# One written-out order of calls per engine, with routing by groups of chunks, in a recurrent block with a mixture of experts

## What was changed

- Routing by group: every four chunks are ranked, get their rows and may be scattered, without waiting for the later groups. Each expert has its own region of rows in DRAM (8320 rows), so that no start depends on the counts of others; a map of 72 entries (`ROW`, `ET`) tells the region row and the expert of each tile.
- The orders of calls are written out for each engine on its own. Chunk 0 of the RWKV block and the shared parts start between the normalisations.
- The statistics of both normalisations use one power on GpSimd of eight columns per chunk; ln/exp on ScalarE for the second is gone.
- The shared expert's chunks 0 to 10 run before the slots, chunks 11 to 15 after them ("late"), with their down projection accumulated straight onto the routed rows. The final sums use one bank.
- wkv: numerator and denominator are `state + q*v` and `state + q` with `q = exp(min(d, 40))`, in place of the tanh form.
- Rows are scaled by the score on GpSimd, all squares are made on ScalarE, and 13 chunks in place of 12 are added into `out` by a DMA.

```diff
-        UU = D2                       -        TR = sb("tr", CHUNK)
+        UU = XI[0]                    +        TR = [sb(f"tr{u}", CHUNK) for u in range(2)]
...
 # SyncE
-                sp.dma_start(XS[n % NXS][:, :], xs_dram[n * P:(n + 1) * P, :])...
+                r = nc.sync.value_load(ROW[0:1, n:n + 1], min_val=0, max_val=XROWS - P)
+                sp.dma_start(XS[n % NXS][:, :], xs_dram[bass.ds(r, P), :])...
 # TensorE
+            def late_part(m, q):
...
+                nc.tensor.matmul(RING[0][:, :], part(SUP, q, P), part(XT, m, CHUNK), start=True, stop=True)...
+                pe.wait_ge(s_hs, 2 * m + q)
+                nc.tensor.matmul(RING[1][:, :], part(SUP, EQ + q, P), part(XT, m, CHUNK), start=True, stop=True)...
+            def final_sum(m):
+                p = SUMS.index(m)
...
+                b = RING[2]
+                nc.tensor.matmul(b[:, :], ident, RR[p % 4], start=True, stop=False)
+                if m < EARLY:
+                    nc.tensor.matmul(b[:, :], ident, part(XT, m, CHUNK), start=False, stop=True).then_inc(s_fy, 1)
+                    return
+                ...                   # 8 matmuls HS x SDN onto b
+            first_transpose(0)
+            z1_transpose(0)
+            logits(0)
+            first_transpose(1)
+            shared_part(0, 0)
...
+            ffn_key(2, 1)
+            ffn_key(2, 2)
+            z1_transpose(5)
+            ffn_value(2, 0)
+            expert_slot(2)
+            ffn_key(2, 3)
+            ffn_value(2, 1)
+            expert_slot(3)
...
 # ScalarE
-                nc.scalar.activation(TT, DD[:, :], ACT.Tanh, scale=0.5).then_inc(s_tt, 1)
+                nc.scalar.activation(QQ, DD[:, :], ACT.Exp).then_inc(s_q, 1)
-            def scale_rows(n):
...
 # GpSimd
+                nc.gpsimd.tensor_tensor(RS[:, a:b], VE[:, a:b], NH[:, 0:2 * TPC], ALU.pow).then_inc(s_rs, 1)
+            def scale_rows(n):
+                nc.gpsimd.tensor_scalar(xs[:, 0:CH], xs[:, 0:CH], xs[:, CH + 1:CH + 2], None, ALU.mult)...
 # VectorE
+            def keep_logits(c):
+                nc.vector.tensor_copy(part(LG, c, TPC * E), BO[:, 0:TPC * E]).then_inc(s_lc, 1)
+            def expert_choice(g):     # maximum, one-hot, running count of 16 tiles
+            def expert_rows(g):       # adds the next row of each expert, then POS
+            def tile_map():           # once, after group 3: ET, ROW, PADS
...
-                nc.vector.scalar_tensor_tensor(batches(DD[:, :]), before(PP), vec(V_FIRST), batches(BK[:, :]),
-                                               ALU.subtract, ALU.subtract).then_inc(s_d, 1)
+                nc.vector.tensor_tensor(batches(DD[:, :]), batches(BK[:, :]), before(PP), ALU.subtract)...
+                nc.vector.tensor_scalar(DD[:, :], DD[:, :], vec(V_FIRST), DMAX, ALU.add, ALU.min)...
-                nc.vector.scalar_tensor_tensor(N2, TT, 1.0, BV[:, :], ALU.subtract, ALU.mult).then_inc(s_n2, 1)
+                nc.vector.tensor_tensor(N2, QQ, BV[:, :], ALU.mult).then_inc(s_n2, 1)
-                nc.vector.scalar_tensor_tensor(dn, tt, 1.0, ba, ALU.add, ALU.mult).then_inc(s_w1b, 1)
-                nc.vector.tensor_tensor(DN[:, :], DN[:, :], TV[:, :], ALU.subtract).then_inc(s_num, 1)
+                nc.vector.tensor_tensor(dn, ba, qv, ALU.add).then_inc(s_num, 1)
-            def ffn_square(c, q):
...
```

More of the change, by code:

```diff
@@ L32 @@
 NVEC = 11
[L34 to L68, removed]
+K_ID, K_TRI, K_ONE, K_E8, K_CAP, K_TILE, K_TOK, K_MASK, K_REG, K_ROW = 0, 128, 256, 384, 392, 456, 536, 600, 728, 736
+NCST = K_ROW + 72
+EARLY = 11
+ADDED = 13
+SUMS = list(range(CHUNKS))
 def program(nc, x, vecs, cst, att_w, f_kw, f_vw, gate_w, sh_up, sh_dn, ex_w, out):
@@ L487, in expert_slot @@
                     last.then_inc(s_dn, 1)
[L489 to L499, removed]
@@ new lines, in _ @@
+            first_transpose(5)
+            z1_transpose(1)
+            logits(5)
+            shared_part(0, 1)
+            first_transpose(6)
+            routing_prefix(0)
+            first_transpose(7)
+            shared_part(1, 0)
+            logits(6)
+            first_transpose(8)
+            shared_part(1, 1)
+            logits(7)
+            first_transpose(9)
+            shared_part(2, 0)
+            logits(8)
+            first_transpose(10)
+            logits(9)
+            first_transpose(11)
@@ new lines, in _ @@
+            shared_part(2, 1)
+            routing_prefix(1)
+            first_transpose(12)
+            shared_part(3, 0)
+            logits(10)
+            key(1)
+            receptance(1)
+            shared_part(3, 1)
+            logits(11)
+            value(1)
+            first_transpose(13)
+            z1_transpose(2)
+            shared_part(4, 0)
+            logits(12)
+            shared_part(4, 1)
+            logits(13)
+            first_transpose(14)
+            shared_part(5, 0)
@@ new lines, in _ @@
+            routing_prefix(2)
+            first_transpose(15)
+            key(2)
+            value(2)
+            pe.wait_ge(s_half, 1)
+            attention_out(0)
+            shared_part(5, 1)
+            receptance(2)
+            logits(14)
+            shared_part(6, 0)
+            z1_transpose(3)
+            logits(15)
+            routing_prefix(3)
+            z2_transpose(0)
+            shared_part(6, 1)
+            shared_part(7, 0)
+            pe.wait_ge(s_wa, 16 * 5)
+            ffn_receptance(0)
@@ new lines, in _ @@
+            expert_slot(5)
+            receptance(5)
+            expert_slot(6)
+            key(5)
+            expert_slot(7)
+            z2_transpose(3)
+            value(5)
+            expert_slot(8)
+            z1_transpose(6)
+            ffn_receptance(3)
+            ffn_key(3, 0)
+            expert_slot(9)
+            ffn_key(3, 1)
+            ffn_key(3, 2)
+            expert_slot(10)
+            ffn_key(3, 3)
+            ffn_value(3, 0)
+            expert_slot(11)
+            attention_out(4)
@@ new lines, in _ @@
+            value(6)
+            expert_slot(18)
+            ffn_key(4, 3)
+            ffn_value(4, 1)
+            expert_slot(19)
+            attention_out(5)
+            ffn_value(4, 2)
+            expert_slot(20)
+            ffn_value(4, 3)
+            expert_slot(21)
+            receptance(7)
+            expert_slot(22)
+            key(7)
+            expert_slot(23)
+            z2_transpose(5)
+            value(7)
+            expert_slot(24)
+            z1_transpose(8)
+            ffn_receptance(5)
@@ new lines, in _ @@
+            key(8)
+            ffn_receptance(6)
+            ffn_key(6, 0)
+            expert_slot(32)
+            ffn_key(6, 1)
+            ffn_key(6, 2)
+            expert_slot(33)
+            z1_transpose(9)
+            ffn_value(6, 0)
+            value(8)
+            expert_slot(34)
+            ffn_key(6, 3)
+            ffn_value(6, 1)
+            expert_slot(35)
+            attention_out(7)
+            ffn_value(6, 2)
+            expert_slot(36)
+            ffn_value(6, 3)
@@ new lines, in _ @@
+            expert_slot(37)
+            receptance(9)
+            expert_slot(38)
+            key(9)
+            expert_slot(39)
+            z2_transpose(7)
+            value(9)
+            expert_slot(40)
+            z1_transpose(10)
+            ffn_receptance(7)
+            ffn_key(7, 0)
+            expert_slot(41)
+            ffn_key(7, 1)
+            ffn_key(7, 2)
+            expert_slot(42)
+            ffn_key(7, 3)
+            ffn_value(7, 0)
+            expert_slot(43)
+            attention_out(8)
@@ new lines, in _ @@
+            first_xt(5)
+            first_xn(6)
+            scores(0)
+            first_xn(7)
+            shared_part(0, 1)
+            first_xt(6)
+            make_h1(1)
+            first_xn(8)
+            first_xt(7)
+            first_xn(9)
+            shared_part(1, 0)
+            receptance(0)
+            first_xt(8)
+            shared_part(1, 1)
+            first_xn(10)
+            first_xt(9)
+            scores(1)
+            first_xn(11)
+            shared_part(2, 0)
+            first_xt(10)
@@ L781, in _ @@
+            ffn_relu(15, 0)
+            ffn_square(15, 0)
+            ffn_relu(15, 1)
+            ffn_relu(15, 2)
+            ffn_square(15, 1)
+            ffn_square(15, 2)
+            ffn_relu(15, 3)
+            ffn_square(15, 3)
         @block.gpsimd
@@ new lines, in _ @@
+            token_numbers()
+            first(0)
+            first(1)
+            first(2)
+            first(3)
+            make_d1(0)
+            first(4)
+            first(5)
+            first(6)
+            first(7)
+            first(8)
+            first(9)
+            make_d1(1)
+            scatter_rows(0)
+            scatter_rows(1)
+            scatter_rows(2)
+            first(10)
+            first(11)
+            first(12)
+            scatter_rows(3)
+            scatter_rows(4)
@@ new lines, in _ @@
```

(204 more changed lines are left out.)

1890 lines of the change are left out of this document (1456 added, 434 removed).

## The program it belongs to

```python
xn = layernorm(x)
# s: RWKV block on xn
h = ln1(xn); hx = shift(h)                      # hx: the token before
k, v, r = mix(h, hx, tmk) @ kw.T, mix(.., tmv) @ vw.T, mix(.., tmr) @ rw.T
#   wkv, a scan over 256 tokens with a running maximum pp:
#   out = (e1*aa + e2*v) / (e1*bb + e2), e1 = exp(pp - p), e2 = exp(u + k - p)
y = xn + (sigmoid(r) * wkv) @ ow.T
h = ln2(y); hx = shift(h)
s = y + sigmoid(mix(h, hx, f_tmr) @ f_rw.T) * (relu(mix(h, hx, f_tmk) @ f_kw.T)**2 @ f_vw.T)
# g: shared expert and the best of 8 experts on xn
top = argmax(xn @ gate_w.T); score = sigmoid(max(xn @ gate_w.T))
moe = _swiglu(xn, shared) + _swiglu(xn * score, expert[top])
out = x + s * silu(moe)
```

## Baseline

| | us |
|---|---|
| median of 3 runs | 562.25 (554.88 to 564.08) |
| span of the profiled execution | 552.1 |
| TensorE matmul busy | 477.2 (86%) |
| VectorE busy | 401.3 (73%) |
| ScalarE busy | 353.4 (64%) |
| GpSimd busy | 279.0 (51%) |

### Profiler output for the unedited kernel

The page is one execution under the profiler, slowest core; times in us unless marked ns, Lnnn a source line. Parts: engine busy times, 40 slices in busy tenths (PEclk is TensorE's granted clock), DMA queues, the critical chain, the costliest instruction groups (busy, mean ns, idle before and its releaser), DMA issues. The chain is left out here.

```text
span 552.1 us, 9051 instructions
## 1 busy us (share of the span) xinstructions
PE 477.2 (86%) x2687; PEld 356.4 (65%) x2687; DVE 401.3 (73%) x808; ACT 353.4 (64%) x707; POOL 279.0 (51%) x329
## 2 busy tenths in 40 slices
PE   1989877879998789979898989898989898869796
PEld 1989444547575556569686868686868777644454
DVE  3553697858795877858696969797878788875345
ACT  4777424656663748576878686969696968554542
POOL 7565003565756375735273737363646464634440
PEclk9999898998999999989999999999999999999799
DMA  6339508210101010126363737373737372438395
GB/s 210 102 89 248 121 0 300 108 42 13 44 20 44 1 49 12 49 55 174 114 202 111 208 106 207 101 216 94 225 100 211 102 207 92 118 115 134 69 184 109
DMA packets 62592, 64.97 MB, mean 118 GB/s; under 512 B 5776, under 2 KB 50705, under 8 KB 62496
## 3 DMA queue, kind: packets, MB, share of 16 engines
q1 hardware_dynamic: 50736, 51.16, 32.5%
q0 software_dynamic: 10656, 11.68, 9.3%
q10 hardware_dynamic: 1152, 1.56, 0.9%
HBM read 46.86 MB, written 21.12 MB: 123 GB/s over the span
## 5 line engine op out<-in xcount | busy, mean ns | idle before, releaser
L857 POOL DMA_INDIRECT routed_out<-xh,xs x71 | 91.1, 1283 | 52.5 <-ACT xh L700 34.9
L849 POOL DMA_INDIRECT tokens_by_expert<-xn,pos x64 | 70.3, 1098 | 35.1 <-issue 18.5
L471 PE MATMUL bank_ring<-xh,ew 128*128 128x128 f32 x568 | 76.8, 279 | 0.0
L471 PEld LDWEIGHTS bank_ring<-xh,ew 128*128 128x128 f32 x568 | 70.8, 194 | 4.5 <-issue 3.8
L1090 DVE TENSOR_TENSOR kk<-rk 128x512 f32<-128x512 f32 x32 | 24.2, 755 | 61.2 <-ACT rk L658 55.6
L427 PE MATMUL bank_out<-fvw,kk 128*128 128x128 f32 x512 | 67.5, 278 | 0.0
L427 PEld LDWEIGHTS bank_out<-fvw,kk 128*128 128x128 f32 x512 | 63.4, 195 | 3.9 <-issue 3.9
L692 ACT ACTIVATE px<-bank_ring 128x256 f32<-128x256 f32 x71 | 27.1, 381 | 36.7 <-PE bank_ring L471 31.3
L831 POOL TENSOR_SCALAR x_sm<-x_mv 128x4 f32<-128x4 f32 x16 | 4.0, 247 | 81.4 <-DVE x_mv L1071 81.4
L485 PE MATMUL bank_ring<-ew,hx 128*128 128x128 f32 x284 | 43.5, 276 | 0.0
L387 PE MATMUL bank_fa<-xr,att 128*128 128x512 f32 x32 | 18.3, 656 | 24.6 <-ACT rk L658 23.8
(11 more groups left out here) (143 smaller groups left out, 1145.4 us busy)
## 6 DMA issues: line engine op xcount, KB each, us to landing
ew<-ex_w SPq DMA_DIRECT2D x71, 384.0 KB
xi<-x SPq DMA_DIRECT2D x20, 256.0 KB, 2.8
tokens_by_expert<-pad_row SPq DMA_DIRECT2D x1, 4686.0 KB, 20.4
xs<-tokens_by_expert SPq DMA_DIRECT2D x71, 66.0 KB
ew<-routed_out SPq DMA_DIRECT2D x16, 256.0 KB, 3.1
out<-xn POOLq DMA_DIRECT2D x12, 256.0 KB, 6.0
routed_out<-xh,xs POOLq DMA_INDIRECT x71, 2.9
tokens_by_expert<-xn,pos POOLq DMA_INDIRECT x64
```

What stands on the lines that cost most here:

```text
L471: last = nc.tensor.matmul(part(GU[n % 2], q, P), part(w, q, P), xt[:, 0:P], start=True, stop=True)
L849: nc.gpsimd.indirect_dma_start(xs_dram, bass.IndirectOffsetOnAxis(ap=POS[:, t:t + 1], axis=0), XN[:, t * XROW:(t + 1) * XROW], None).then_ ...
L857: nc.gpsimd.indirect_dma_start(routed_dram, bass.IndirectOffsetOnAxis(ap=XS[(n - 2) % NXS][:, CH:CH + 1].bitcast(i32), axis=0), XH[n % NXH ...
```

## On the chip

Run time went down by 6.9%.

The changed kernel takes 514.07 us (median of 4 runs, 512.56 to 515.77) against 558.57 us (552.61 to 564.08): a ratio of 0.931, with a 95% interval from 0.926 to 0.937. The profiled execution spans 512.5 us, 39.6 us less than that of before.

The account below looks back on a forecast made before the run. TensorE was taken to bound the kernel in most stages, but not at the ends; 552.1 - 12 - 4 (head) - 10 (slots) - 5 (late shared parts) = 521 us, range 498 to 546 us.

Parts of the forecast that it names:

- The head: Before the slots: 12 of 24.1 us of TensorE idle time before 100 us saved, and 4 of 16.6 up to 250 us.
- The slots: From 250 to 500 us: less work on VectorE and ScalarE saves 10 of TensorE's 25.7 us of idle time.
- VectorE's saving: Per chunk, VectorE loses two squares and a weighted sum and gains a clamp: a net 2 us of about 21.
- The late shared parts: Five shared-expert chunks after the slots: the second identity matmul and the copy fall away, saving 5 us.
- The nothing for the tail: After the slots: no gain taken, as the sums now share one bank.
- The other side: In the head, engines queue behind a late one, above all VectorE: 30 us longer, about 575 us; slower had chance 0.06.

## Review

### Why the prediction came out right, and where its steps were off

The prediction was 521 us, from 552.1 us less 12 and 4 us of idle TensorE time in the head, 10 in the slots and 5 for saved matmuls. Measured: 514 us against 559, or 512.5 against 552.1 in the two profiles.

**The main cause is that TensorE waits less, in idle time and inside its busy time; it does not work less.** Counted at their unhindered pace, the matmuls take 435 us before and 433 after, and the rest of the span fell from 117 to 80 us. Two parts of the change carry this; without either, most of the gain is gone:

- The interleaved head. With the first normalisation and the routing put in a row ahead of the RWKV and shared-expert calls, the kernel took 557.2 us in place of 514.1; all of it was in the head, whose gap went from 50 to 93 us. With the scatters held until all groups are ranked it took 556.6 us. In both kernels the last scatter also went out late (42.7 and 38.5 us later), so the overlap of TensorE's calls and the early scatters are shown together and not apart. The kernel before also has a head in a row, with a gap of only 69.5 us, so by that comparison some 23 of the 43 us come from the way in which the new orders run one.
- The late shared parts. With all 16 shared chunks ahead of the slots it took 542.5 us. The tail stayed at 114 us though it lost 22 us of matmuls.

With both out the profile spans 583.9 us, 32 us above the kernel before. The new order pushes 54 us of work out of the head and leaves four RWKV chunks for the tail; in these runs it pays only with an interleaved head and a filled tail.

Step by step:

- *The head: half of the idle time before 100 us, 12 us, and 4 up to 250 us, from normalisation overlapped with the first chunks.* The direction is right and the size close, but not in the measure in which it was forecast. TensorE is idle for 23.9 of the first 100 us, as before (24.1), and for 37.1 us of the whole head against 40.6. What fell is the waiting inside its busy time: in the same 100 us it does about 68 us of work in place of 54, and the head's gap, idle time and that waiting together, fell by 19.7 us (69.5 to 49.8) against the 16 forecast. The prediction had said that part of the busy time is waiting, and had put no number on it.
- *The slots: 10 us by relief of VectorE and ScalarE.* The gap fell by 11.9 us and the idle time by 9.8 (20.7 to 10.9), near the 10, but the reason is only half right. The relief itself was small: in this stage VectorE is busy for 187.6 us against 192.2, and ScalarE for 170.4 against 176.8. The arithmetic alone, put into the kernel before, gave 1.0% (interval -0.1 to 2.2%) and left the slots' gap at 25.8 of 28.0 us; it took only 2.7 us off VectorE there. In the new order the rescaling on GpSimd is worth 9.4 us of this stage. I had priced VectorE's saving at 2 us per chunk, 32 in all; its busy time fell by 7. The clamp was cheaper than estimated (558 ns for 0.7 us). But the small 128x4 calls of the first normalisation are now VectorE's, 13.1 us in all, the logits copies add 2.9 us, and the group ranking comes on top. `xk`, VectorE's mix for the channel part's keys, rose from 746 to 1064 ns, 5.1 us in all, since five of its 16 calls met a two-input call of GpSimd. The rescaling costs 809 ns on GpSimd against 398 on ScalarE.
- *The late shared parts: 5 us of saved matmuls, and nothing in the tail.* The first half holds: ten identity records fewer are 4.3 us of work (2.7 in the count of all matmuls, as twelve more small ones came in elsewhere). The nothing for the tail failed. The parts fill a tail that its matmuls do not set; in the changed kernel that is worth 26 us of span. I priced the move by the work that it removes, and not by the place into which it goes.
- *The other side: VectorE, in order, delays the head by 30 us.* It did not come. TensorE waited 6.1 us once for the ranking, and VectorE was busy 79.4 of the first 100 us, 60.2 before. But the fragility is real in the neighbouring orders: with the head in a row, GpSimd's queue stood for 31.4 us before its first two differences, and the last scatter went out 43 us later.

That the sum came so close is in part luck. The new orders without the interleaved head and the late parts are 32 us longer than the kernel before, and the two parts together bring 71 back; neither figure is in the sum, and it meets only their difference. The 8.5 us by which the profiled span is under 521 are 3.7 in the head, 1.9 in the slots, and 3.0 in the tail with the saved work (5.3 and 2.7 against 5), with a rounding of 0.1.

Only the two head orders, the shared parts, the rescaling and the arithmetic of the change in the old order were tried. How much of the slots' 11.9 us is due to the written-out order itself stays open, as does the effect of the single bank of the sums.

### What to carry to other kernels

Count TensorE's instructions at their unhindered pace, stage by stage, and set that against the stage's length; busy time hides waits in it. Idle time hides them too: here TensorE was as idle as before in the first 100 us and did 14 us more of work. Where a stage keeps its length when it loses matmuls, something else sets it, and independent matmuls belong there: here five shared chunks moved into it were worth 26 us, and the work saved by the same move 4.3. Where engines run in order, price a new order as a whole: against a net gain of 40 us the interleaved head is worth 43 and the late parts 26, and the order without them is slower than the old one. When an instruction's mean duration changes, look at its single calls before a cause is named: `xk` at 1064 ns is eleven calls of 0.75 us and five of 1.76.

### What the runs showed of the hardware

- **A VectorE call whose tensors all lie in on-chip memory runs up to about 1 us longer beside a two-input call of GpSimd.** In the changed kernel five of the 16 calls of `xk` (the channel mix, two tensors in) overlap one of GpSimd's `rw` (the RWKV output, a product) or `d` (a difference), both 128x512 with two inputs, and take 1.75 to 1.79 us. The other eleven take 0.74 to 0.75 us, also beside a scatter, and also one beside the rescaling (128x128, one input), which itself took 1.17 us there against 0.60 at best. VectorE's `x`, which reads one input from the matmuls' accumulation memory (`bank_fb`), keeps its 0.69 us beside `d`, five times out of five. One of each:

```profile
197.93 1.48 POOL L1605 TENSOR_TENSOR rw<-den_num,lq 128x512 f32<-128x512 f32 x1
198.19 1.76 DVE L2134 SCALAR_TENSOR_TENSOR xk<-d,vectors,h 128x512 f32<-128x512 f32 x1
...
169.93 1.17 POOL L1619 TENSOR_SCALAR xs<-xs 128x128 f32<-128x128 f32 x1 [0.20 <-DMA xs<-tokens_by_expert]
169.96 0.75 DVE L2134 SCALAR_TENSOR_TENSOR xk<-d,vectors,h 128x512 f32<-128x512 f32 x1
...
184.28 1.03 POOL L1583 TENSOR_TENSOR d<-h 128x512 f32<-128x512 f32 x1 [1.12 <-ACT h L952]
184.58 0.69 DVE L2117 TENSOR_TENSOR x<-bank_fb,xn 128x512 f32<-128x512 f32 x1 [0.61 <-PE bank_fb L386]
```

  With the rescaling back on ScalarE no `xk` meets such a call and all take about 0.75 us, but seven calls of `tn` (VectorE's gated numerator) meet `d` and take 1.41 to 2.48 us against 0.69, so what one call saves comes back on others. The kernel before has it as well (a scan of 1.22 us takes 1.93 beside `d`). The clamp, with one tensor input, took 0.49 us alone and up to 1.87 beside `rw` in the kernel before with the new arithmetic. The Trainium skill, "GPSIMD Engine Reference", section 1 (Specifications), says that GpSimd shares its memory interfaces with VectorE and contends with instructions that have two inputs there or run in a two-port performance mode. `xk` and `x` agree with the first; in which mode the clamp ran no trace shows.
- GpSimd's rescaling of 128x128 float32 took 597 ns at least and 809 on average, against 398 on ScalarE. The Trainium skill, "GPSIMD Engine Reference", section 4.1 (Engine selection), calls one-input work on GpSimd roughly line-rate; against ScalarE's time it took twice as long here.
- The changed kernel's head ran TensorE at a mean granted clock of 0.91, that of before at 0.98. Between 30 and 45 us and between 100 and 115 us its mean was 0.66, a mixture of the two levels of 2.4 and 1.2 GHz. Before both falls TensorE had stood idle in pieces: from 25 to 35 us it was busy for 7.3 of 10 us, from 100 to 105 us for 1.5 of 5. The two stretches:

```profile
30.00:45.00 15.00, 12.64 (x48) 9.05 (x49) 13.51 (x65) 12.07 (x27) 6.33 (x5) 0.66 0.18 55
100.00:115.00 15.00, 8.93 (x34) 5.77 (x33) 11.56 (x24) 7.56 (x14) 12.18 (x13) 0.66 0.11 36
```

The kernel with the smaller gap so had the lower mean clock in its head; the time lost to it is part of the 49.8 us of gap that the head still has.
